# A mixture-of-experts layer behind latent attention: routing masks and running counts on GpSimd, ranking in two parts, scaling of routed rows after the sum of probabilities

## The chip, the cores and the metric

One core of one Trainium2 chip runs the whole program as a single launch. The metric is the time of that launch on the device in microseconds, the median of three runs. All traces here are of one profiled execution.

## The reference

Four layers follow one another on 2048 tokens (4 batches of 512) with 512 channels: attention over 64 latent positions per batch, a feed-forward layer, a second attention, and a mixture of experts. The change lies where the second attention and the routing of the mixture run together. Cut to what matters:

```python
x = x + _L1_xattn_ref(_layernorm(x), ctx, Wq, Wkv_expand, Wout)   # 16 heads, causal, softmax over 64
xf = _layernorm(x).reshape(-1, 512)                               # "routed rows"
logits = xf @ w_router.T                                          # 64 experts
top_vals, top_idx = jax.lax.top_k(logits, 4)
w_tok = softmax(top_vals)
order = argsort(top_idx.reshape(-1)); counts = bincount           # rank of each token in its expert's queue
tok_ec, w_ec = first 64 tokens of each expert, and their weights
combined.at[tok_ec].add(expert(xf[tok_ec]) * w_ec)  +  shared expert(xf)
```

The rank of a token in its expert's queue is the number of earlier tokens that chose the same expert. It needs, for each group of tokens, a mask (which experts each token chose) and a running count over all groups before.

## The kernel before, in words

The program has several blocks; the change is in the last one, `main_block`, which holds the feed-forward layer, the second attention and the mixture of experts. Each engine walks one list of units, `plan`, made by `main_plan`, and takes from it what concerns it, in that order. The order of the work on PE (TensorE), VectorE (DVE), ScalarE (ACT), GpSimd (POOL) and the DMA queue SP is therefore written out by hand in that list; semaphores do the rest.

The second attention runs in 32 steps: 4 batches of 2 halves of the heads by 4 tiles of 128 tokens. `step(g)` lists what step `g` does; units of later steps are worked on ahead. In the order of the list before:

- `r_scale`: VectorE scales a row tile that leaves the attention by its mean and deviation (`r_n`, a call of line 623). Its input comes from GpSimd (`rstd`, lines 617 and 619), which waits for VectorE's statistics (`r_stats`, lines 608 to 613) at the end of the step before.
- `s` of step g+3: PE makes the scores (`sc`), VectorE takes the maximum (`a_mx`, L1626) and subtracts it (`a_probs`, L1630).
- `p` of step g+1: PE turns the probabilities into a bank of `tb`, ScalarE and VectorE split them into a high part and a remainder, `a_pt_lo` (L1741).
- `soft` of step g+3: ScalarE the exponential, VectorE the sum (L1636) and its reciprocal (L1640), GpSimd the product (L1158).
- `x` (the next batch turned, split into `a_xt_lo`), `res` (VectorE adds the attention's output to the rows), `v` of step g (PE, 12 matrix products into `acc`), `w` (PE, L1319, values folded with the output weights; VectorE splits off `a_v`), `q` (PE, 12 products, split off `a_q_lo`).

The units of `routing(g)` follow each step, and handle two row tiles at a time (`HALF = 2`), so that each batch has a first and a second choice:

- `rl`: PE makes the logits (L1339); VectorE finds the four best (`choose`, to L1676): it writes `r_hot`, one mark for each token, choice and expert, adds those marks up to the mask (`r_mask`, L1667 and L1671), and adds the mask to the running count (`r_msum`, `r_seen`, L1674 and L1676). GpSimd writes the token numbers into a payload (L1168).
- `r_exp`, `rc`, `r_w` one step later: ScalarE the exponential of the best logits; PE counts by products with the mask (`cumulate`, L1350 to L1353); VectorE multiplies the marks with the counts, sums, and marks the slot (`rank`: `r_ranked`, `r_rankk`, `r_slothot`); then `weigh` (`r_esum`, `r_erc`, `r_w`); GpSimd writes the weights into the payload (L1174).
- `rt` one step later: PE makes the table of slots (L1363).

Two banks of `tb` serve all these units of PE in turn (`TURNS`): a unit may start only when the unit two places earlier has had its bank read, on VectorE or ScalarE (`FREED`).

After the last step a tail finishes the routing of the last two pairs of tiles between units of the shared expert, gathers rows (GpSimd's DMA), and runs 32 pairs of experts. Weights come through seven buffers; a buffer's next load (SP, L973 to L977) waits for the products that read it.

Of the kernel before, what the change touches and what calls it, by code (L numbers as in the profile page):

```python
# [22 lines left out]
ALU = mybir.AluOpType  # L23
# [4 lines left out]
NB, S, D = 4, 512, 512  # L28
# [598 lines left out]
def main_plan():  # L627
# [40 lines left out]
    def step(g):  # L668

        out = []  # L670
        n = g - ST - 2
        if n >= 0 and n % M < ST:
            out.append(("r_scale", n // M, n % M))
# [4 lines left out]
        if g + 3 < STEPS:  # L678
            out.append(("soft", *divmod(g + 3, M)))
        for b in range(1, NB):  # L680
            out += [("x", b, k) for k, lag in enumerate((-1, 0, 1, 2)) if g == (b - 1) * M + lag]
        if g >= 1 and (g - 1) % M >= ST:
            out.append(("res", *divmod(g - 1, M)))
# [21 lines left out]
    def routing(g):  # L705
        out = []
        for lag, kinds in ((4, ("rt",)), (3, ("r_exp", "rc", "r_w")), (2, ("rl",)), (1, ("rx",)), (0, ("r_stats",))):
# [37 lines left out]
def main_block(nc, d, semaphores, ident, row_consts, x1, x2, sums_d, xn_d):  # L745
# [140 lines left out]
    with ExitStack() as ctx:  # L886
# [218 lines left out]
        def _(pool):  # L1105
# [27 lines left out]
            for u in plan:  # L1133
# [28 lines left out]
                elif kind == "rl":  # L1162
                    n = 2 * u[1] + u[2]
                    pool.wait_ge(hot_done, n + 1)
                    if n >= 1:
                        pool.wait_ge(t_full, full(("rt", (n - 1) // 2, (n - 1) % 2)))
# [442 lines left out]
        def _(dve):  # L1609
# [32 lines left out]
            def choose(u):  # L1642
# [17 lines left out]
                else:  # L1660
                    dve.wait_ge(pay_done, n * 2)
                dve.tensor_tensor(hot[:, :, :, :],
# [3 lines left out]
                dve.wait_ge(hot_done, n + 1)  # L1666
                dve.tensor_tensor(mask2[:, :, :, :], hot[:, 0::2, :, :], hot[:, 1::2, :, :], ALU.add).then_inc(mask2_done, 1)  # L1667
                dve.wait_ge(mask2_done, n + 1)
                if n >= 1:
                    dve.wait_ge(t_full, full(("rc", (n - 1) // 2, (n - 1) % 2)))  # L1670
                dve.tensor_tensor(mask[:, :, :], mask2[:, 0, :, :], mask2[:, 1, :, :], ALU.add).then_inc(mask_done, 1)  # L1671
                if n + 1 < 2 * NB:
                    dve.wait_ge(mask_done, n + 1)
                    dve.tensor_tensor(mask_sum[:, :], mask[:, 0, :], mask[:, 1, :], ALU.add).then_inc(msum_done, 1)  # L1674
                    dve.wait_ge(msum_done, n + 1)
                    dve.tensor_tensor(seen[:, (n + 1) % 2, :], seen[:, n % 2, :], mask_sum[:, :], ALU.add)\  # L1676
                        .then_inc(seen_done, 1)
# [10 lines left out]
            def rank(u):  # L1688
# [6 lines left out]
                dve.tensor_reduce(rank_k[:, :, :], ranked[:, :, :, :], AX, ALU.add).then_inc(rankk_done, 1)  # L1695
# [214 lines left out]
```

## Time and profile before

| | |
|---|---|
| median of three runs | 1642.64 us (1640.85 to 1645.42) |
| profiled execution | 1639.59 us, its span 1637.6 |
| busy share of the span | PE 89%, VectorE 42%, ScalarE 23%, GpSimd 22% |
| granted PE clock, mean over the execution | 0.947 of full speed |
| second attention with routing | about 850 to 1150 us from the span's start |
| mixture of experts | from about 1190 us on |

A clock of 1.00 is 2.4 GHz and 0.50 is 1.2 GHz; a value between says that a stretch holds parts of both. Waits of an engine are given with the instruction that ended them. PE's busy time is no measure of its speed, so its waits and its clock are read, not its share.

### The profile page before, as it was taken

What the parts mean: (1) busy time and instruction counts of PE and PEld (TensorE: products, weight loads), DVE (VectorE), ACT (ScalarE), POOL (GpSimd) and SP (SyncE); (2) the same over time, 40 slices, a digit from 0 to 9 for tenths busy, and PEclk for the clock granted to TensorE, in tenths of its full rate; (3) what the DMA queues carried; (4) which work ended last, traced back from release to release, by engine and by line L of the source; (5) the groups of instructions that cost most, each with busy time, mean ns of one, the idle gap of its engine ahead of it and who ended that gap; (6) DMA issues with size and microseconds to landing.
All of it is one profiled execution on the core that took longest, in us unless ns stands there. A gap on an engine that the chain in (4) does not pass through costs nothing.

```text
span 1637.6 us, 18550 instructions
## 1 busy us (share of the span) xinstructions
PE 1461.5 (89%) x7000; PEld 1025.8 (63%) x7000; DVE 693.7 (42%) x1328; ACT 369.3 (23%) x659; POOL 357.2 (22%) x382
## 2 busy tenths in 40 slices
PE   5849999995999999999989888998899999999980
PEld 4527888884888888887766666666544444444430
DVE  3336566553544325226346776767511111111114
ACT  3322222221432221222322222222211111111110
POOL 1001111110222424215412321222212222222210
PEclk9988999996998999999999989999999999999995
DMA  7967333534321101001112320234679999999968
GB/s 223 365 221 180 84 97 96 117 103 145 114 71 58 52 1 58 20 27 39 52 32 85 135 84 20 78 135 166 274 275 396 399 394 397 399 395 396 400 242 312
DMA packets 121298, 292.17 MB, mean 178 GB/s; under 512 B 19200, under 2 KB 36608, under 8 KB 121216
## 3 DMA queue, kind: packets, MB, share of 16 engines
q1 hardware_dynamic: 96368, 240.44, 41.2%
q10 hardware_dynamic: 17680, 33.82, 5.5%
q0 software_dynamic: 7168, 16.78, 4.2%
q8 instruction: 55, 0.90, 0.2%
q14 instruction: 27, 0.22, 0.0%
HBM read 240.41 MB, written 50.59 MB: 178 GB/s over the span
## 4 chain that ended last, share of the span: by engine, by line
PE 50%; DVE 11%; SPq 6%; DMA 5%; issue 2%; POOL 2%; ACT 1%; DVEq 0%; POOLq 0%; ACTq 0%
PE sc L1408 7%; PE tb L102 5%; PE tb L103 4%; PE tb L104 4%; PE acc L102 4%; PE acc L104 4%; PE acc L103 4%; PE acc L1429 4%; PE acc L1386 3%; SPq L974 2%; SPq L977 2%; PE acc L1382 2%; PE sc L102 2%; PE sc L104 2%; PE sc L103 2%
## 5 line engine op out<-in xcount | busy, mean ns | idle before, releaser
L1109 POOL TENSOR_TENSOR f_h_lo<-f_h,f_h_hi 128x512 fp32r<-128x512 f32 x64 | 83.0, 1297 | 311.0 <-ACT f_h_hi L1531 311.0
L1843 DVE TENSOR_TENSOR e_h<-e_sg,sc 128x384 f32<-128x384 f32 x32 | 17.7, 554 | 240.1 <-PE sc L1408 240.1
L1753 DVE TENSOR_TENSOR f_h<-f_relu 128x512 f32<-128x512 f32 x64 | 53.5, 835 | 134.2 <-ACT f_relu L1527 128.9
L102 PE MATMUL tb<-f_xt_hi,up_hi 128*128 128x512 f32 x256 | 105.3, 411 | 3.3 <-DVE a_kbd L1784 2.2
L103 PE MATMUL tb<-f_xt_hi,up_lo 128*128 128x512 f32 x256 | 103.8, 405 | 0.0
L104 PE MATMUL tb<-f_xt_lo,up_hi 128*128 128x512 f32 x256 | 103.1, 403 | 0.0
L102 PE MATMUL acc<-dn_hi,f_h_hi 128*128 128x512 f32 x256 | 100.1, 391 | 0.5 <-POOL f_h_lo L1109 0.5
L104 PE MATMUL acc<-dn_lo,f_h_hi 128*128 128x512 f32 x256 | 99.7, 389 | 0.0
L103 PE MATMUL acc<-dn_hi,f_h_lo 128*128 128x512 f32 x256 | 99.6, 389 | 0.0
L1429 PE MATMUL acc<-e_wd,e_ht 128*64 128x512 f32 x384 | 89.5, 601 | 8.2 <-DVE e_ht L1846 8.2
L1408 PE MATMUL sc<-e_wg,e_xgt 128*64 128x384 f32 x512 | 88.3, 487 | 3.8 <-DMA e_wu<-in_L_ffn_w_up 2.9
L97 POOL TENSOR_TENSOR e_carriers<-ident 1x1 f32<-1x1 f32 x64 | 23.8, 371 | 310.4 <-ACT e_y L1601 306.5
L1408 PE MATMUL sc<-e_wu,e_xgt 128*64 128x384 f32 x512 | 88.1, 486 | 0.0
L1531 ACT CAST f_h_hi<-f_h 128x512 fp32r<-128x512 f32 x64 | 39.8, 621 | 192.1 <-PE acc L104 135.3
L453 POOL TENSOR_TENSOR a_probs<-a_probs,a_rc 128x512 f32<-128x512 f32 x32 | 33.4, 1043 | 182.9 <-DVE a_rc L580 182.9
L1408 PEld LDWEIGHTS sc<-e_wg,e_xgt 128*64 128x64 f32 x512 | 37.2, 137 | 56.4 <-issue 53.1
L1527 ACT ACTIVATE f_relu<-tb 128x512 f32<-128x512 f32 x64 | 38.2, 597 | 139.5 <-PE tb L104 139.4
L1408 PEld LDWEIGHTS sc<-e_wu,e_xgt 128*64 128x64 f32 x512 | 37.7, 137 | 44.9 <-issue 41.9
L102 PEld LDWEIGHTS tb<-f_xt_hi,up_hi 128*128 128x128 f32 x256 | 50.7, 198 | 15.0 <-DVE a_kbd L1784 3.0
L1158 POOL TENSOR_TENSOR a_probs<-a_probs,a_rc 128x512 f32<-128x512 f32 x32 | 33.4, 1043 | 117.1 <-DVE a_rc L1640 117.1
L1601 ACT ACTIVATE e_y<-acc,e_sweight 128x512 f32<-128x512 f32 x32 | 22.0, 687 | 161.5 <-PE acc L1429 161.5
L104 PEld LDWEIGHTS tb<-f_xt_lo,up_hi 128*128 128x128 f32 x256 | 50.6, 198 | 11.2
(243 smaller groups left out, 3334.4 us busy)
## 6 DMA issues: line engine op xcount, KB each, us to landing
e_wg<-in_L_ffn_w_gate SPq DMA_DIRECT2D x64, 768.0 KB, 18.3
e_wu<-in_L_ffn_w_up SPq DMA_DIRECT2D x64, 768.0 KB, 20.1
e_wd<-in_L_ffn_w_down SPq DMA_DIRECT2D x64, 768.0 KB, 19.2
v_hi_d<-f_v2hi ACTq DMA_DIRECT2D x16, 512.0 KB, 4.6
v_lo_d<-f_v2lo ACTq DMA_DIRECT2D x16, 512.0 KB, 6.0
a_v_hi<-v_hi_d SPq DMA_DIRECT2D x16, 512.0 KB, 6.6
a_v_lo<-v_lo_d SPq DMA_DIRECT2D x16, 512.0 KB, 10.2
o_parts<-sums_d SPq DMA_DIRECT2D x16, 512.0 KB, 7.7
```

Source lines behind the costliest of these rows:

```text
L102: pe.matmul(out, l_hi, r_hi, start=first, stop=False)
L103: pe.matmul(out, l_lo, r_hi, start=False, stop=False)
L104: return pe.matmul(out, l_hi, r_lo, start=False, stop=last)
L453: pool.tensor_tensor(probs[:, n % NPR, :, :], probs[:, n % NPR, :, :], rc[:, n % 2, :].unsqueeze(2).to_broadcast([P, HH, L]), ALU.mult).th ...
L1109: pool.tensor_tensor(h_lo[:, c % 2, :], h_f[:, :], h_hi[:, c % 2, :].bitcast(F32), ALU.subtract)\
L1158: pool.tensor_tensor(pr, pr, rc[:, n % 2, :].unsqueeze(2).to_broadcast([P, GH, L]), ALU.mult)\
L1386: mm = pe.matmul(out, ws[:, k, i * P:(i + 1) * P], rxt[b][:, k, :], start=(k == 0), stop=(k == KT - 1))
L1408: mm = pe.matmul(out[c, 0:EI], xgt[:, q % 2, k, c], weights[(2 * q + j) % NSLOT][:, k, :], start=(k == 0), stop=(k == KT - 1))
L1429: mm = pe.matmul(yb[c, :], ht[:, t, c], wd[(2 * q + j) % NSLOT][:, t, :], start=(t == 0), stop=(t == IT - 1))
L1527: act.activation(relu[:, :], bank(u), ACT.Relu).then_inc(t_act, 1)
L1531: act.copy(h_hi[:, c % 2, :], h_f[:, :]).then_inc(h_hi_done, 1)
L1753: dve.tensor_tensor(h_f[:, :], relu[:, :], relu[:, :], ALU.mult).then_inc(h_done, 1)
```

## The change

The four additions that make the mask and the running count go from VectorE (`choose`) to GpSimd, ahead of its payload. `rank` is cut: its last operation, `r_slothot`, becomes `slot_columns` and runs after `weigh`. `r_exp` and `rc` go from the end of the routing units of a step into the step itself, ahead of `res` and `v`; `r_scale` goes from the head of the step to behind `soft`. In the tail, whose list is written out, only the two changes inside the units apply.

```diff
@@ -668,17 +668,20 @@
     def step(g):
 
         out = []
-        n = g - ST - 2
-        if n >= 0 and n % M < ST:
-            out.append(("r_scale", n // M, n % M))
         if g + 3 < STEPS:
             out.append(("s", *divmod(g + 3, M)))
         if 0 <= g + 1 < STEPS:
             out.append(("p", *divmod(g + 1, M)))
         if g + 3 < STEPS:
             out.append(("soft", *divmod(g + 3, M)))
+        n = g - ST - 2
+        if n >= 0 and n % M < ST:
+            out.append(("r_scale", n // M, n % M))
         for b in range(1, NB):
             out += [("x", b, k) for k, lag in enumerate((-1, 0, 1, 2)) if g == (b - 1) * M + lag]
+        n = g - ST - 4
+        if n >= 0 and n % M < ST and n % HALF == 1:
+            out += [(kind, n // M, n % M // HALF) for kind in ("r_exp", "rc")]
         if g >= 1 and (g - 1) % M >= ST:
             out.append(("res", *divmod(g - 1, M)))
         if g >= 0:
@@ -704,7 +707,7 @@
 
     def routing(g):
         out = []
-        for lag, kinds in ((4, ("rt",)), (3, ("r_exp", "rc", "r_w")), (2, ("rl",)), (1, ("rx",)), (0, ("r_stats",))):
+        for lag, kinds in ((4, ("rt",)), (3, ("r_w",)), (2, ("rl",)), (1, ("rx",)), (0, ("r_stats",))):
             n = g - ST - 1 - lag
             if n >= 0 and n % M < ST and n // M < NB:
                 b, st = divmod(n, M)
@@ -1162,6 +1165,19 @@
                 elif kind == "rl":
                     n = 2 * u[1] + u[2]
                     pool.wait_ge(hot_done, n + 1)
+                    pool.tensor_tensor(mask2[:, :, :, :], hot[:, 0::2, :, :], hot[:, 1::2, :, :], ALU.add)\
+                        .then_inc(mask2_done, 1)
+                    pool.wait_ge(mask2_done, n + 1)
+                    if n >= 1:
+                        pool.wait_ge(t_full, full(("rc", (n - 1) // 2, (n - 1) % 2)))
+                    pool.tensor_tensor(mask[:, :, :], mask2[:, 0, :, :], mask2[:, 1, :, :], ALU.add).then_inc(mask_done, 1)
+                    if n + 1 < 2 * NB:
+                        pool.wait_ge(mask_done, n + 1)
+                        pool.tensor_tensor(mask_sum[:, :], mask[:, 0, :], mask[:, 1, :], ALU.add).then_inc(msum_done, 1)
+                        pool.wait_ge(msum_done, n + 1)
+                        pool.wait_ge(seen_done, n + 1)
+                        pool.tensor_tensor(seen[:, (n + 1) % 2, :], seen[:, n % 2, :], mask_sum[:, :], ALU.add)\
+                            .then_inc(seen_done, 1)
                     if n >= 1:
                         pool.wait_ge(t_full, full(("rt", (n - 1) // 2, (n - 1) % 2)))
                     t = u[1] * ST + u[2] * HALF
@@ -1659,22 +1675,11 @@
                     dve.wait_ge(c_ld, 96)
                 else:
                     dve.wait_ge(pay_done, n * 2)
+                    dve.wait_ge(mask2_done, n)
                 dve.tensor_tensor(hot[:, :, :, :],
                                   eid[:, :].unsqueeze(1).unsqueeze(1).to_broadcast([P, TOPK, HALF, NE]),
                                   idx_f[:, :, :].rearrange("p i k -> p k i").unsqueeze(3)
                                   .to_broadcast([P, TOPK, HALF, NE]), ALU.is_equal).then_inc(hot_done, 1)
-                dve.wait_ge(hot_done, n + 1)
-                dve.tensor_tensor(mask2[:, :, :, :], hot[:, 0::2, :, :], hot[:, 1::2, :, :], ALU.add).then_inc(mask2_done, 1)
-                dve.wait_ge(mask2_done, n + 1)
-                if n >= 1:
-                    dve.wait_ge(t_full, full(("rc", (n - 1) // 2, (n - 1) % 2)))
-                dve.tensor_tensor(mask[:, :, :], mask2[:, 0, :, :], mask2[:, 1, :, :], ALU.add).then_inc(mask_done, 1)
-                if n + 1 < 2 * NB:
-                    dve.wait_ge(mask_done, n + 1)
-                    dve.tensor_tensor(mask_sum[:, :], mask[:, 0, :], mask[:, 1, :], ALU.add).then_inc(msum_done, 1)
-                    dve.wait_ge(msum_done, n + 1)
-                    dve.tensor_tensor(seen[:, (n + 1) % 2, :], seen[:, n % 2, :], mask_sum[:, :], ALU.add)\
-                        .then_inc(seen_done, 1)
 
             def weigh(n):
                 dve.wait_ge(e_done, n + 1)
@@ -1693,6 +1698,8 @@
                                   .to_broadcast([P, TOPK, HALF, NE]), ALU.mult).then_inc(t_dve, 1)
                 dve.wait_ge(*FREED[u])
                 dve.tensor_reduce(rank_k[:, :, :], ranked[:, :, :, :], AX, ALU.add).then_inc(rankk_done, 1)
+
+            def slot_columns(n):
                 dve.wait_ge(rankk_done, n + 1)
                 if n >= 1:
                     dve.wait_ge(t_full, full(("rt", (n - 1) // 2, (n - 1) % 2)))
@@ -1818,6 +1825,7 @@
                     choose(u)
                 elif kind == "r_w":
                     weigh(2 * u[1] + u[2])
+                    slot_columns(2 * u[1] + u[2])
                 elif kind == "rc":
                     rank(u)
                 elif kind == "rt":
```

VectorE, around the first choice of the first batch and the step after it, before (`a_mx` and `a_probs` are the maximum and the difference of `s`, `r_x_bn` and `r_x_mv` the statistics of a row tile):

```order
L1662 TENSOR_TENSOR r_hot<-r_eid,r_idxf 128x512
L1667 TENSOR_TENSOR r_mask_3444<-r_hot 128x256
L1671 TENSOR_TENSOR r_mask<-r_mask_3444 128x128
L1674 TENSOR_TENSOR r_msum<-r_mask 128x64
L1676 TENSOR_TENSOR r_seen<-r_seen,r_msum 128x64
L608 BN_STATS r_x_bn<-a_xr 128x6
L97 TENSOR_TENSOR r_x_carrier<-ident 1x1
L613 BN_AGGR r_x_mv<-r_x_bn 128x2
L623 TENSOR_SCALAR r_n<-a_xr,r_x_mv,r_x_rs 128x512
L1626 TENSOR_REDUCE a_mx<-sc 128x8
L1630 TENSOR_TENSOR a_probs<-sc,a_mx 128x512
L1741 TENSOR_TENSOR a_pt_lo<-tb,a_pt_hi 128x512
```

and with the change:

```order
L1679 TENSOR_TENSOR r_hot<-r_eid,r_idxf 128x512
L608 BN_STATS r_x_bn<-a_xr 128x6
L97 TENSOR_TENSOR r_x_carrier<-ident 1x1
L613 BN_AGGR r_x_mv<-r_x_bn 128x2
L1642 TENSOR_REDUCE a_mx<-sc 128x8
L1646 TENSOR_TENSOR a_probs<-sc,a_mx 128x512
L1748 TENSOR_TENSOR a_pt_lo<-tb,a_pt_hi 128x512
L1652 TENSOR_REDUCE a_sm<-a_probs 128x8
L1656 RECIPROCAL a_rc<-a_sm 128x8
L623 TENSOR_SCALAR r_n<-a_xr,r_x_mv,r_x_rs 128x512
L1748 TENSOR_TENSOR a_xt_lo<-tb,a_xt_hi 128x512
L1696 TENSOR_TENSOR r_ranked<-r_hot,tb 128x512
```

The four mask operations are gone from VectorE, and `r_n` stands behind the reciprocal, ahead of `a_xt_lo`.

GpSimd at the same place, with the change (before, the payload L1168 followed `a_probs` directly):

```order
L1161 TENSOR_TENSOR a_probs<-a_probs,a_rc 128x512
L1168 TENSOR_TENSOR r_mask_3444<-r_hot 128x256
L1173 TENSOR_TENSOR r_mask<-r_mask_3444 128x128
L1176 TENSOR_TENSOR r_msum<-r_mask 128x64
L1179 TENSOR_TENSOR r_seen<-r_seen,r_msum 128x64
L1184 TENSOR_TENSOR r_payload<-r_hot,r_tid 128x8x64
L617 TENSOR_TENSOR r_x_ve<-r_x_mv,row_consts 128x1
```

The mask operations stand between the product of the probabilities and the payload, and `rstd` (L617) behind them.

PE, in the step that counts after a second choice (the products into `acc` are `v`, those with `r_seen` and `r_mask` the counting), with the change; before, the five rows of the counting stood behind `v` and `w` (`a_wo,a_vbd`):

```order
L1310 MATMUL tb<-ident,a_probs 128x128 x4
L1366 MATMUL tb<-r_seen,r_ones 128x64
L1369 MATMUL tb<-r_mask,r_before 128x64
L1366 MATMUL tb<-r_seen,r_ones 128x64
L1368 MATMUL tb<-r_mask,r_ones 128x64
L1369 MATMUL tb<-r_mask,r_before 128x64
L102 MATMUL acc<-a_v_3413,a_pt_hi 128x512
L103 MATMUL acc<-a_v_3413,a_pt_lo 128x512
```

The counting, with its waits for the mask and for a bank, now comes before the twelve products of `v`.

## Rows read from the trace of the kernel before

**Rows 1.** The chain that ended last: start us, us, what.

```profile
1442.58 5.18 PE sc L1408 x32
...
1543.04 25.31 DMA e_wu<-in_L_ffn_w_up
```

**Rows 2.** Stretches: us, each engine's busy us, PEclk, DMA share, GB/s.

```profile
926.00:1140.00 214.00, 189.49 (x949) 142.59 (x948) 153.26 (x348) 56.05 (x102) 47.07 (x60) 0.93 0.24 85
930.00:934.00 4.00, 3.28 (x8) 2.65 (x9) 2.72 (x6) 1.10 (x2) 1.05 (x1) 0.57 0.01 2
...
960.80:967.60 6.80, 5.50 (x21) 3.85 (x22) 5.33 (x12) 2.05 (x5) 1.56 (x2) 0.51 0.21 77
...
1170.00:1180.00 10.00, 10.00 (x36) 5.82 (x35) 3.69 (x10) 2.09 (x3) 1.56 (x2) 0.87 0.28 117
```

**Rows 3.** PE's waits from 926 to 1146: us in total, times, longest.

```profile
PE tb L1319 <- DVE a_pt_lo L1741: 6.0, 5, 3.0
PE tb L102 <- DVE a_pt_lo L1741: 6.0, 4, 2.3
PE tb L1350 <- DVE a_pt_lo L1741: 4.0, 4, 2.0
PE tb L1327 <- DVE a_v L1741: 3.0, 4, 1.2
PE tb L1294 <- DVE a_v L1741: 2.1, 4, 0.7
PE tb L1327 <- DVE a_xt_lo L1741: 0.9, 2, 0.5
...
PE tb L1363 <- POOL r_payload L1174: 0.3, 1, 0.3
```

**Rows 4.** The timeline around two choices of the first batch: start us, us, what.

```profile
953.99 0.69 DVE L1662 TENSOR_TENSOR r_hot<-r_eid,r_idxf 128x512 f32<-128x512 f32 x1
954.72 0.42 DVE L1667 TENSOR_TENSOR r_mask<-r_hot 128x256 f32<-128x256 f32 x1
...
955.06 0.48 PE L102 MATMUL acc<-a_v,a_pt_hi 128*128 128x512 f32 x1
...
955.18 1.01 DVE L1671 TENSOR_TENSOR r_mask<-r_mask 128x128 bf16<-128x128 f32 x1
...
956.56 0.69 DVE L608 BATCH_NORM_STATS2 r_x_bn<-a_xr 128x6 f32<-128x512 f32 x1
...
958.56 0.55 DVE L623 TENSOR_SCALAR r_n<-a_xr,r_x_mv,r_x_rs 128x512 f32<-128x512 f32 x1 [1.03 <-POOL r_x_rs L619]
959.02 0.68 DVE L1626 TENSOR_REDUCE a_mx<-sc 128x8 f32<-128x512 f32 x1
...
960.34 0.68 DVE L1741 TENSOR_TENSOR a_pt_lo<-tb,a_pt_hi 128x512 fp32r<-128x512 f32 x1
...
979.84 0.48 PE L102 MATMUL acc<-a_v,a_pt_hi 128*128 128x512 f32 x1
...
979.93 0.69 DVE L1662 TENSOR_TENSOR r_hot<-r_eid,r_idxf 128x512 f32<-128x512 f32 x1
```

**Rows 5.** Groups by line on GpSimd: busy us, mean ns, idle before.

```profile
L1109 POOL TENSOR_TENSOR f_h_lo<-f_h,f_h_hi 128x512 fp32r<-128x512 f32 x64 | 83.0, 1297 | 311.0 <-ACT f_h_hi L1531 311.0
...
L1117 POOL TENSOR_TENSOR f_y<-f_y,f_gamma 128x512 f32<-128x512 f32 x16 | 24.2, 1511 | 1.7 <-DVE f_y L623 1.7
...
L617 POOL TENSOR_TENSOR r_x_ve<-r_x_mv,row_consts 128x1 f32<-128x1 f32 x16 | 3.0, 190 | 52.1 <-DVE r_x_mv L613 52.1
```

**Rows 6.** The timeline of VectorE at 749 and in the tail.

```profile
749.85 1.36 DVE L623 TENSOR_SCALAR a_xl<-a_xl,a_x_mv,a_x_rs 128x512 f32<-128x512 f32 x1
...
1167.10 0.69 DVE L1699 TENSOR_TENSOR r_slothot<-r_eid,r_rankk 128x512 f32<-128x512 f32 x1
1167.71 0.15 DVE L1681 TENSOR_REDUCE r_esum<-r_e 128x2 f32<-128x8 f32 x1
...
1170.72 0.29 DVE L1671 TENSOR_TENSOR r_mask<-r_mask 128x128 bf16<-128x128 f32 x1
```

## The prediction

> **What bounds the kernel now.** I read the page first: PE is the busiest engine by far, so time goes where PE stands still or runs slowly. Then the chain that ended last: until the piece at 1442.58 it runs through PE, after it through the weight transfers of the last block, the last of which is waited for 25.31 us from 1543.04 on [rows 1]. Does a gain in the attention block reach the end, then? The stretches say yes: at 1170 to 1180 the DMA engines are at 0.28, the seven weight buffers being full [rows 2]. The next transfer waits until an expert's buffer has been read, so the tail as a whole starts with the first expert, and what comes earlier there comes earlier at the end, one for one.
>
> The change works in the second attention block, 926 to 1140. PE's waits there stand in one view: eleven lines, 24.4 us in all, of which the seven shown make 22.3, nearly all on VectorE's `a_pt_lo` and its neighbours [rows 3]. To these comes the clock: a mean of 0.93 over 214 us is 0.07 x 214 = 15.0 us lost at the lower of its two levels (1.2 against 2.4 GHz). It is lost in six stretches, most right after a long wait: 930 to 934 at 0.57 costs 1.7 us, 960.8 to 967.6 at 0.51 costs 3.3 [rows 2]. Waits and lost clock make 39.4 us; the rest is work that stays the same.
>
> **Routed rows' scaling, moved.** At a step's head `r_n` waits 1.03 us for GpSimd and takes another 0.46 until the next start, with `a_mx` and `a_pt_lo` behind it [rows 4]: 1.49 us ahead of what PE waits for. Behind the sum of probabilities its input is long there. From the four waits before `q` (L102) this takes 1.49 each, so 6.0 becomes about 1.0; together with the masks it takes all 6.0 before `w` (L1319) [rows 3]. Now `r_n` stands ahead of `a_xt_lo`, so the waits on that one stay.
>
> **Masks on GpSimd.** VectorE loses four operations in each of six choices, 954.72 to 956.56, 1.84 us [rows 4]. On GpSimd the trace has no such shape. Bounds: 0.19 us, an addition of one column, and 1.51, `f_y` at 512 columns while VectorE disturbs it; in proportion between 190 ns at 1 column and 1297 at 512 [rows 5] I take 0.74 for 256 columns, 0.47 for 128, 0.33 for each 64, with 0.08 between. The mask is then ready 1.37 us after `r_hot` ends (bounds 0.5 and 3.2). The whole series of 2.2 us and the payload behind it hold up GpSimd's next `rstd`, which `r_n` now needs later anyway.
>
> **Counting ahead of the values.** This gives time back. PE now waits for the mask before `v`, almost 3 us of work that used to hide it. In a second choice PE reaches this place at 979.84; `r_hot` ends at 979.93 + 0.69 = 980.62, the mask is ready at 981.99: a wait of 2.15, three times [rows 4]. In the first choices of two batches the bank must be free too; it is that of `p`, which `a_pt_lo` reads. From `r_hot`'s end at 954.68, 0.97 for the statistics (956.56 until `r_n` begins to wait at 957.53) and 2.00 from `a_mx` to the end of `a_pt_lo` give 957.65, against PE at 955.06: 2.59, twice [rows 4]. In the third batch no `x` stands between, so the bank is another's and the mask alone leaves about 1.0. Six new waits, 12.6 us. They replace what stood later in those steps: the 4.0 before the counting (L1350) and nearly all of the 3.0 and 2.1 on `a_v` [rows 3], since `ranked` now runs while `v` does. The statistics' carrier, one element with two inputs, may meet a mask on GpSimd; at worst it waits out the 0.74, I take 0.2, three times: 0.6.
>
> **Ranking in two parts** only puts `r_slothot` behind the weights. In the tail the payload waits for the weights and PE for the payload, and the weights begin (`r_esum`) 0.61 us after `r_slothot` does [rows 6]; in the other order these 0.6 are gained. `r_exp` ahead of a cast on ScalarE costs nothing, since that engine works 56 of 214 us [rows 2]; without that cover an operation as short as `r_esum`'s 0.15 [rows 6], six times, would be 0.9.
>
> **The sum.** Waits after: `q` 1.0, `a_v` 0.4, small ones that stay 2.5, new ones 12.6, carrier 0.6: 17.1, against 24.4, saves 7.3. Clock after: five new waits over 2 us, each a single one with dense work behind it as at 930 [rows 2], at 1.7 each: 8.5; one more stretch that followed small waits only, 1.7: 10.2 against 15.0, saves 4.8. Tail 0.6. Together 12.7 us. The profiled execution took 1639.59 (its span of 1637.6 and 2.0 around it), 3.05 under the median of the runs, 1642.64; 12.7 off give 1626.9 for it and **1629.9** for the median.
>
> **Rivals.**
> *The clock stays up.* If the new waits do not lower it, the saving is 7.3 + 15.0 + 0.6 = 22.9: 1619.7. For it: they are fewer and stand apart, in a block with less waiting around them. Against it: 2.2 us is about the length that lowered it at 930 [rows 2, 3]. Chance 0.14.
>
> *GpSimd holds `r_n`.* The last steps of the mask took 1.01 us on VectorE beside the payload and 0.29 without it [rows 4, 6]; a scaling of the same form as `r_n`, `a_xl` at 749.85, took 1.36 beside GpSimd [rows 6], where `r_n` takes 0.55. In its new place `r_n` runs beside GpSimd's product of probabilities, which the reciprocal releases too. If GpSimd gets there first, `r_n` costs 0.81 more; it stands ahead of an `a_xt_lo` that PE waits for in six steps: 4.9 given back, a saving of 7.8, 1634.8. Against it: VectorE's queue has `r_n` directly behind the reciprocal, and `r_mask` at 954.72, first in the same race, was not held (0.42) [rows 4]. The Trainium skill, GPSIMD Engine Reference, 1. Specifications, says that GpSimd shares its SBUF interfaces with VectorE and contends with instructions in a two-port mode or with two SBUF inputs. By that rule this case comes out at 1634.8, and the two rows of `r_mask` agree with it. Chance 0.18.
>
> *Little is left.* Both at once: `r_n` held, and as much clock lost as before: 7.3 - 4.9 + 0.6 = 3.0, 1639.6. For it: 24.4 us of waits [rows 3] do not explain all of the slow stretches, so their number need not follow the waits. Against it: both must happen. Chance 0.14.
>
> *The mask comes late: slower.* If each GpSimd operation takes the 1.51 of `f_y` [rows 5], the mask is ready 3.18 us after `r_hot`. The three second choices wait 1.81 longer, so does the third batch's first, the other two 0.22: 7.7 more, waits of 24.8. Six long waits at 3.3 of clock each, as at 960.8 [rows 2], make 19.8. That is 44.6 against 39.4, and in the tail the first mask comes some 1.6 after PE's unit, 1.0 net: 6.2 slower, 1648.8. It decides where the six waits, their clock included, cost more than (39.4 - 4.5) / 6 = 5.8 us each. Against it: the operations have at most half of `f_y`'s columns. Chance 0.08.
>
> **How the numbers follow.** The forecast has 0.46; its own range is 1625 to 1635. The rivals have 0.14, 0.18, 0.14 and 0.08. What differs by less than 0.3%, 4.9 us, a measurement of this kernel can't tell from no change: faster means under 1637.7. Faster: 0.46 + 0.14 + 0.18 = 0.78; same 0.14; slower 0.08. The range runs from 1621, which cuts half of the first rival off, to 1640, the third, and leaves out about 0.15. Masks at the lower bound would save some 3 us more, which lies within it.
>
> **What would show it.** Before `q` and `w`, PE's waits on `a_pt_lo` fall from 12.0 us to under 1.5; at the counting, now ahead of `v`, stand six waits, five of 2.1 to 2.6 and one of about 1.0. `r_mask` on GpSimd takes about 0.74 and 0.47. `r_n` stays at 0.55; at 1.0 or more the second rival holds. The clock over the block is at about 0.95, and the first expert's products start some 12 us earlier. The prediction is wrong if the block shortens and the end does not follow, if the waits at the counting pass 3.5 us, or if the clock loss grows.

## The result, and the profile after

The changed kernel takes 1622.0 us in the median of four executions (1613.5 to 1626.5), against 1642.1 for the kernel before: a ratio of 0.9868, interval 0.9825 to 0.9912. Six more executions, taken later beside another kernel, gave 1619.9 and 0.9856 (0.9819 to 0.9893). The sign was forecast, the size was not: 1629.9 had been predicted, and the result lies some 8 to 10 us below that, below the forecast's own range of 1625 to 1635. The profiled execution took 1621.11, its span 1619.3.

TensorE's (PE's) waits in the same stretch of the program, each engine line with what it waited for, us in total, times, longest:

```profile
PE tb L1366 <- issue: 7.2, 4, 2.0
PE tb L1366 <- DVE a_pt_lo L1748: 4.5, 2, 2.2
PE tb L1343 <- DVE r_n L623: 3.2, 1, 3.2
PE tb L102 <- DVE a_pt_lo L1748: 0.7, 1, 0.7
PE tb L1343 <- DVE a_xt_lo L1748: 0.7, 2, 0.4
PE tb L1310 <- DVE a_q_lo L1748: 0.7, 3, 0.2
PE tb L1220 <- DVE a_xl L623: 0.5, 2, 0.3
```

L1366 is the counting, now ahead of `v`: six waits, 11.7 us, where 12.6 were forecast ("issue" is the wait for the mask, which the view does not name). The 12.0 us before `q` and `w` [rows 3] have shrunk to 0.7. The wait on `r_n` belongs to the tail. Without it 14.3 us are left, against 24.4.

The clock, by stretches (us, each engine's busy time, PEclk, DMA share, GB/s):

```profile
926.00:1122.00 196.00, 180.93 (x960) 135.01 (x959) 145.75 (x328) 57.44 (x103) 60.92 (x85) 0.99 0.26 91
...
953.00:957.00 4.00, 3.60 (x14) 2.95 (x15) 3.64 (x7) 0.99 (x3) 2.38 (x4) 0.57 0.00 0
...
1024.00:1031.00 7.00, 4.75 (x25) 3.11 (x24) 6.23 (x12) 1.97 (x5) 4.12 (x8) 1.00 0.00 0
```

0.99 stands where 0.93 stood [rows 2]: some 2 us are lost in the block, not 15. One of the six waits was followed by a slow stretch (953 to 957). The wait at 1024, of the same 2.25 us at the same place of the next batch, was not. So a wait of one length has no fixed price in clock, not even at one place.

VectorE, GpSimd and PE around the first choice of the first batch (start us, us, what):

```profile
949.84 0.69 DVE L1679 TENSOR_TENSOR r_hot<-r_eid,r_idxf 128x512 f32<-128x512 f32 x1
950.61 0.73 POOL L1168 TENSOR_TENSOR r_mask<-r_hot 128x256 f32<-128x256 f32 x1 [3.59 <-DVE r_hot L1679]
951.42 0.45 POOL L1173 TENSOR_TENSOR r_mask<-r_mask 128x128 bf16<-128x128 f32 x1
951.95 0.30 POOL L1176 TENSOR_TENSOR r_msum<-r_mask 128x64 bf16<-128x64 bf16 x1
...
952.66 0.68 DVE L1748 TENSOR_TENSOR a_pt_lo<-tb,a_pt_hi 128x512 fp32r<-128x512 f32 x1
953.40 0.24 PE L1366 MATMUL tb<-r_seen,r_ones 128*128 128x64 bf16 x1 [2.25 <-DVE a_pt_lo L1748]
953.66 0.78 PE L102 MATMUL acc<-a_v,a_pt_hi 128*128 128x512 f32 x1
954.44 1.04 POOL L1161 TENSOR_TENSOR a_probs<-a_probs,a_rc 128x512 f32<-128x512 f32 x1
954.55 1.22 DVE L623 TENSOR_SCALAR r_n<-a_xr,r_x_mv,r_x_rs 128x512 f32<-128x512 f32 x1 [0.19 <-POOL r_x_rs L619]
```

The masks take 0.73 and 0.45, as estimated (0.74, 0.47). In the first-choice step of each of the first three batches GpSimd's product starts just ahead of `r_n`, which then takes 1.22 instead of 0.55 [rows 4]. This is the mechanism of the second rival, but it costs PE nothing at this place.

In the tail PE's waits read:

```profile
1135.71 0.72 PE L1343 MATMUL tb<-ident,r_n 128*128 128x128 f32 x4 [3.15 <-DVE r_n L623]
...
1150.83 3.29 PE L1379 MATMUL tb<-r_payload,r_slothot 128*64 128x128 f32 x16 [2.22 <-POOL r_payload L1190]
1162.43 1.93 PE L1379 MATMUL tb<-r_payload,r_slothot 128*64 128x128 f32 x16 [0.75 <-POOL r_payload L1190]
1172.81 2.48 PE L1424 MATMUL sc<-e_wg,e_xgt 128*64 128x384 f32 x14 [0.91 <-DVE e_xgt L1846]
```

The two payload waits sum to 2.97, before to 3.04: the 0.6 forecast for the cut did not come. The first expert's first product starts at 1172.81, before at 1191.05; the span is 18.3 shorter, so what came earlier there did come earlier at the end, one for one.

### The profile page after: what moved, and what is told of

It is laid out like the page before. It is cut to its first block, busy times and chain, and to the rows that moved or that the text cites. A ratio compares the mean times of both kernels' runs of the same rounds, so it can differ in the third digit from the quotient of the medians.

```text
span 1619.3 us, 18550 instructions
## 1 busy us (share of the span) xinstructions
PE 1454.1 (90%) x7000; PEld 1019.8 (63%) x7000; DVE 681.6 (42%) x1298; ACT 370.3 (23%) x659; POOL 374.3 (23%) x412
## 4 chain that ended last, share of the span: by engine, by line
PE 53%; DVE 7%; SPq 7%; DMA 5%; issue 2%; POOL 2%; ACT 1%; POOLq 0%; DVEq 0%; ACTq 0%
PE sc L1424 7%; PE tb L102 5%; PE acc L102 5%; PE acc L104 5%; PE acc L103 5%; PE tb L104 4%; PE tb L103 4%; PE acc L1445 3%; PE acc L1402 3%; SPq L977 3%; SPq L980 2%; PE sc L102 2%; PE sc L104 2%; PE sc L103 2%; PE acc L1398 2%
## 5 line engine op out<-in xcount | busy, mean ns | idle before, releaser
L1424 PE MATMUL sc<-e_wg,e_xgt 128*64 128x384 f32 x512 | 88.3, 487 | 4.3 <-DMA e_wu<-in_L_ffn_w_up 3.4
L453 POOL TENSOR_TENSOR a_probs<-a_probs,a_rc 128x512 f32<-128x512 f32 x32 | 33.5, 1046 | 182.8 <-DVE a_rc L580 182.8
L103 PEld LDWEIGHTS tb<-f_xt_hi,up_lo 128*128 128x128 f32 x256 | 51.0, 199 | 10.6
```

The lines of the kernel that those rows point to most:

```text
L103: pe.matmul(out, l_lo, r_hi, start=False, stop=False)
L453: pool.tensor_tensor(probs[:, n % NPR, :, :], probs[:, n % NPR, :, :], rc[:, n % 2, :].unsqueeze(2).to_broadcast([P, HH, L]), ALU.mult).th ...
L1424: mm = pe.matmul(out[c, 0:EI], xgt[:, q % 2, k, c], weights[(2 * q + j) % NSLOT][:, k, :], start=(k == 0), stop=(k == KT - 1))
```

## Splitting the time: full clock and lost clock

Every execution comes with its span and its mean granted clock. Span times clock is what the span would be at the full clock; the rest is lost clock. This is bookkeeping, not a cause: a slow stretch that lies inside a wait for a transfer costs nothing, and the clock has three digits, 0.8 us either way. It is useful all the same, as the first part hardly moves from execution to execution. Over 58 executions of the kernel before it is 1547 to 1555, while the lost clock goes from 80 to 104. Nearly all spread of this kernel is clock.

| kernel | executions | median us | ratio to before | full clock, mean | lost clock, mean |
|---|---|---|---|---|---|
| before | 58 | 1643.1 | 1 | 1550.7 | 91.0 |
| changed | 4 and 6 | 1622.0, 1619.9 | 0.9868 (0.9825 to 0.9912), 0.9856 (0.9819 to 0.9893) | 1544.8 | 74.3 |
| scale_only | 4 | 1623.2 | 0.9888 (0.9855 to 0.9921) | 1543.5 | 79.1 |
| masks_only | 10 | 1639.3 | 0.9980 (0.9952 to 1.0009) | 1549.4 | 88.3 |
| count_only | 10 | 1647.4 | 1.0026 (1.0003 to 1.0048) | 1557.6 | 87.4 |
| count_after_v | 4 | 1622.2 | 0.9901 (0.9863 to 0.9938) | 1535.6 | 84.2 |
| late_count | 6 | 1617.3 | 0.9855 (0.9818 to 0.9893) | 1538.6 | 78.4 |
| x_first | 6 | 1614.4 | 0.9817 (0.9785 to 0.9850) | 1536.7 | 75.8 |
| filled | 12 | 1642.0 | 0.9995 (0.9969 to 1.0022) | 1562.2 | 78.9 |
| after_filled | 6 | 1618.9 | 0.9857 (0.9828 to 0.9886) | 1546.2 | 70.9 |
| x_first_filled | 6 | 1609.4 | 0.9790 (0.9763 to 0.9816) | 1536.9 | 71.0 |

The change saves 5.9 us at the full clock and 16.7 of lost clock. The means of lost clock are uncertain by about 1 to 3 us each (standard error over the executions), those at the full clock by about 1.

The traces show where in the program the clock is lost (half of the time that a stretch spends at the lower level). Ahead of 840 us, where the change touches nothing, the 13 profiled executions lose between 42 and 55 us: this part of the spread has nothing to do with the kernel compared. From 926 us to the first expert's first product they lose 17.0 us in before, masks_only and count_only; 8.5 in scale_only and count_after_v; 6.8 in filled; 5.1 in late_count and rank_whole; 3.4 in the changed kernel and x_first; 1.7 in the changed kernel's second trace and after_filled; nothing in x_first_filled. So the traces bear out that the change takes lost clock out of its own block. Each is of one execution, and stands beside the means, not in their place.

## The experiments: one part at a time

Theories 1 to 3 were formed on the profile above and are spelled out in the first expectation; theory 5 was formed on the runs of this section (there is no theory 4).

**The scaling alone** (units of `step`):

```diff
-        n = g - ST - 2
-        if n >= 0 and n % M < ST:
-            out.append(("r_scale", n // M, n % M))
         if g + 3 < STEPS:
             out.append(("s", *divmod(g + 3, M)))
...
             out.append(("soft", *divmod(g + 3, M)))
+        n = g - ST - 2
+        if n >= 0 and n % M < ST:
+            out.append(("r_scale", n // M, n % M))
```

> The kernel before, with r_scale alone moved behind soft. Theory 1 (the moved scaling and the masks on GpSimd take TensorE's waits away, and the clock stays up once they are few; the early counting only costs): waits before q (L102) on a_pt_lo fall from 6.0 us to about 1, those before w from 6.0 to about 1.5, all waits of the block from 24.4 to 13 or 14, lost clock from 15 to 7 to 10: 1624 to 1630 us. Theory 2 (the early counting is what took the waits and the lost clock away): at most 5 us below the kernel before, 1637 or more. Theory 3 (every wait near 2 us lowers the clock, the changed kernel's profile was a lucky one): waits as in theory 1, clock loss 12 or more: about 1630.

Measured: 0.9888, nearly the whole gain of the change: 7.2 us at the full clock, 12 of lost clock. PE's waits (of its profile, in the view of the first fence):

```profile
PE tb L1319 <- DVE a_pt_lo L1741: 2.8, 2, 1.4
PE tb L1350 <- DVE a_pt_lo L1741: 2.8, 4, 0.8
...
PE tb L102 <- DVE a_pt_lo L1741: 1.9, 2, 1.2
```

The waits before `q` fell from 6.0 to 1.9, those before `w` to 2.8 [rows 3]. Theory 2 falls: the early counting does not carry the gain.

**The masks alone** (the four additions go from `choose` to GpSimd as in the change; scaling, counting and ranking as before):

```diff
                 elif kind == "rl":
                     n = 2 * u[1] + u[2]
                     pool.wait_ge(hot_done, n + 1)
+                    pool.tensor_tensor(mask2[:, :, :, :], hot[:, 0::2, :, :], hot[:, 1::2, :, :], ALU.add)\
+                        .then_inc(mask2_done, 1)
...
```

> The kernel before, with the masks and running counts alone moved to GpSimd (scaling at the step's head, counting late, ranking whole). Theory 1: 1.84 us come off VectorE ahead of a_pt_lo in six steps; the waits before w fall by 4 to 5 us, the sum from 24.4 to 18 or 19, clock loss from 15 to 10 or 12: 1631 to 1636 us. Theory 2: within 3 us of the kernel before, 1639 or more, since the mask then comes later to a counting that already waits. Theory 3: waits as in theory 1, the clock as before: about 1636.

Measured: 0.9980, no difference: 1639.3 us, where theory 1 had expected 1631 to 1636 and theory 2 1639 or more. The waits before the counting shrank, those before `w` grew from 6.0 [rows 3] to:

```profile
PE tb L1332 <- DVE a_pt_lo L1743: 8.2, 6, 3.2
```

VectorE's group of `r_n` from 926 to 1140 (busy us, mean ns, idle before it), and then one instance in its timeline, show why:

```profile
L623 DVE TENSOR_SCALAR r_n<-a_xr,r_x_mv,r_x_rs 128x512 f32<-128x512 f32 x12 | 6.6, 547 | 18.4 <-POOL r_x_rs L619 18.4
```

```profile
959.33 0.55 DVE L623 TENSOR_SCALAR r_n<-a_xr,r_x_mv,r_x_rs 128x512 f32<-128x512 f32 x1 [3.11 <-POOL r_x_rs L619]
```

In the trace of before the same group stands idle for 12.2 us; where it waited 1.03 [rows 4] it now waits 3.11. What VectorE no longer does itself GpSimd does ahead of the `rstd` that VectorE waits for at the head of the step. The masks pay only once the scaling has left that place: with it moved, masks and cut ranking together (late_count below) bring the full-clock time 4.9 below that of the scaling alone.

**The early counting alone** (masks on VectorE, scaling at the head):

```diff
+        n = g - ST - 4
+        if n >= 0 and n % M < ST and n % HALF == 1:
+            out += [(kind, n // M, n % M // HALF) for kind in ("r_exp", "rc")]
...
-        for lag, kinds in ((4, ("rt",)), (3, ("r_exp", "rc", "r_w")), (2, ("rl",)), (1, ("rx",)), (0, ("r_stats",))):
+        for lag, kinds in ((4, ("rt",)), (3, ("r_w",)), (2, ("rl",)), (1, ("rx",)), (0, ("r_stats",))):
```

> The kernel before, with r_exp and rc alone moved ahead of v and the ranking cut (masks on VectorE, scaling at the step's head). Theory 1: slower; the three second choices wait about 2.3 us for the mask and the first ones longer, up to 6, since statistics and scaling stand between on VectorE; the waits before q and w stay; 1645 to 1655 us. Theory 2: faster, about 1630. Theory 3: slower by the new waits and their clock, 1650 or more.

Measured: 1.0026, slower by about 4 us, as theory 1 had it: 6.9 more at the full clock. The counting waits 18.0 us:

```profile
PE tb L1353 <- DVE a_pt_lo L1746: 10.6, 2, 5.8
PE tb L1353 <- issue: 7.4, 4, 2.1
```

But theory 3, which had expected 1650 or more, fails on the clock: waits up to 5.8 us came in, and lost clock did not grow (87.4 in the mean; 17.0 from 926 us to the first expert, as in the trace of before).

**Counting behind `v`** (from the changed kernel; `w` follows it):

```diff
-        n = g - ST - 4
-        if n >= 0 and n % M < ST and n % HALF == 1:
-            out += [(kind, n // M, n % M // HALF) for kind in ("r_exp", "rc")]
...
         if g >= 0:
             out.append(("v", *divmod(g, M)))
+        n = g - ST - 4
+        if n >= 0 and n % M < ST and n % HALF == 1:
+            out += [(kind, n // M, n % M // HALF) for kind in ("r_exp", "rc")]
```

> The changed kernel, with r_exp and rc put right behind v and ahead of w. Theory 1: the six waits before the counting (11.7 us) vanish behind the 3 us of v; small waits of 1 to 2 us in all come back before w or on a_v; 9 to 12 us below the changed kernel: 1609 to 1614 us, clock over the block at 0.98 or more. Theory 2: the time of the changed kernel or more, 1620 to 1628. Theory 3: 1605 to 1612, with no slow stretch left in the block.

Measured: 1622.2 us, 9.2 less than the changed kernel at the full clock, as theory 1 expected, but 10 more of lost clock (uncertain by 3), so that no gain is left. Theory 3, too, had expected fewer slow stretches with fewer waits. The time is theory 2's, whose main claim had fallen with scale_only. PE's longest waits in the block are now these two groups:

```profile
PE tb L1335 <- DVE a_xt_lo L1748: 4.7, 2, 2.4
...
PE tb L1343 <- DVE r_ranked L1696: 1.7, 1, 1.7
```

They stand before `w` and `rx`, ahead of small products. In its trace the first of the two waits before `w` was followed by the full clock, the second and the one before `rx` by a slow stretch each, 3.4 us lost in all. So the trace puts only a part of the 10 us on these waits. From this came theory 5: a wait right ahead of the twelve products of `v` costs little clock, one among the small units `w`, `rx`, `rl` and the counting costs much.

## The experiments: where the clock goes

**The changed kernel again**, for its spread:

> The changed kernel itself, for the spread of its time and clock beside the next two. Of every execution the span times its granted clock is what it would take at the full clock, and the rest of the span is lost clock. So far the changed kernel has 1542 to 1547 us at the full clock and 66 to 78 lost, the kernel before 1548 to 1552 and 80 to 104. Theory 3 (the trace of the changed kernel was a lucky one; each wait has its price): the lost clock comes out nearer 85 over more executions, the median above 1627. Theory 5 (waits that stand ahead of the twelve products of v cost little clock, those among the small units w, rx, rl cost much): lost clock 70 to 80, median 1618 to 1624.

Measured: 1619.9 us, lost clock 74.2 (64 to 85). The trace of after was not a lucky one. This second trace is of the slowest of the changed kernel's ten executions (1627.71 us). It has the same six waits of 1.26 to 2.25 us, and no lost clock in the block (stretch, busy times, PEclk, DMA share, GB/s):

```profile
926.00:1130.00 204.00, 188.84 (x1005) 141.00 (x1004) 150.47 (x337) 59.75 (x107) 64.53 (x88) 1.00 0.26 94
```

What makes it slow stands ahead of the block: there it loses 54.6 us before 840, the first trace 47.8.

**Counting late** (the changed kernel with `r_exp` and `rc` back among the routing units, the reverse of the diff of count_only):

> The changed kernel with r_exp and rc back among the routing units, behind v, w and q (masks on GpSimd, scaling moved and ranking cut as in the change). At the full clock it has none of the 11.7 us of waits ahead of v, and 3 to 6 us come back before w, rx and the counting: 1536 to 1541 us. Theory 1: lost clock as in the changed kernel, 75: about 1615. Theory 5: the waits stand among small units again, lost clock 80 to 88: 1618 to 1627, no better than the changed kernel in spite of fewer waits.

Measured: 6.2 us less than the changed kernel at the full clock, so this is what the early counting costs; lost clock 78.4 against 74.3, between the two theories, a difference about as large as its uncertainty (3). In time the two cannot be told apart (0.9855 and 0.9856 beside the same executions of before).

**Scaling behind `x`** (from count_after_v):

```diff
-        n = g - ST - 2
-        if n >= 0 and n % M < ST:
-            out.append(("r_scale", n // M, n % M))
         for b in range(1, NB):
             out += [("x", b, k) for k, lag in enumerate((-1, 0, 1, 2)) if g == (b - 1) * M + lag]
+        n = g - ST - 2
+        if n >= 0 and n % M < ST:
+            out.append(("r_scale", n // M, n % M))
```

> The kernel with the counting behind v, and with the scaling of routed rows moved once more, behind x. Its two waits of 2.4 us before w were on a_xt_lo behind an r_n that GpSimd held at 1.20 us: they fall to 1.1 each. At the full clock 1532 to 1534 us (the counting behind v alone had 1534 to 1537). Theory 1 and 3: lost clock falls with the waits, from 84 to 78 or less, time 1608 to 1614. Theory 5: the waits left stand among small units still, lost clock 80 to 85, time 1614 to 1619.

Measured: the two waits fell from 2.4 to 0.9 each, full clock 1536.7, a little above what was expected, lost clock 75.8, below what theory 5 had. 1614.4 us; against the changed kernel beside the same executions of before 0.4% less, with intervals that overlap. At the full clock it is no better than count_after_v (1536.7 against 1535.6): of the 2.9 us that left these two waits 2.4 came back before `rx`: 1.7 on `r_n`, which now comes later, and 0.7 on `r_ranked`.

```profile
PE tb L1343 <- DVE r_ranked L1696: 2.4, 3, 1.7
PE tb L1335 <- DVE a_xt_lo L1748: 1.8, 2, 0.9
PE tb L1343 <- DVE r_n L623: 1.7, 2, 0.8
```

**Waits filled** (the kernel before; the products' results are never read):

```diff
+    FILLS = {(6, "q"): 8, (7, "w"): 3, (9, "w"): 10, (9, "rx"): 3, (11, "rc"): 2, (12, "q"): 4, (14, "q"): 6, (15, "w"): 3,
+             (17, "w"): 2, (17, "rx"): 2, (19, "rc"): 2, (22, "q"): 3, (25, "rc"): 7, (25, "rx"): 4, (27, "rc"): 2}
...
+                elif kind == "fill":
+                    pe.wait_ge(s_free, u[1] + 3)
+                    for _ in range(u[2]):
+                        src = wq_hi if u[1] < 22 else rxt[0]
+                        pe.matmul(sc[:, u[1] % 2, :], src[:, 0, 0:P], src[:, 0, :], start=True, stop=True)
```

> The kernel before, with 61 extra products of 128x512 on TensorE (some 0.25 us each, 15 us in all, their results never read) put into 15 of the places where TensorE waits in the block: ahead of q in four steps, of w in four, of rx in three and of the counting in four. They use none of VectorE's time, so the waits are filled, not shortened. If the clock is lost because TensorE stands idle among small units (theories 1 and 5): lost clock from about 90 to 75 to 80, the part at the full clock 1550 to 1555, time 1627 to 1634. If the lost clock came from something else that the moved scaling changes (VectorE, GpSimd, chance of the execution): lost clock stays at 86 to 92, time 1640 to 1648.

Measured: lost clock 78.9, 12 less than before, and 11.5 more at the full clock, so 1642.0, no difference in time. The clock went the way of theories 1 and 5, the time did not: the products were longer than meant. The 16 that read the routed rows, recorded as 32, took 14.8 us (groups by line: busy us, mean ns):

```profile
L1470 PE MATMUL sc<-r_xt 128*128 128x512 f32 x32 | 14.8, 605 | 0.0
...
L1470 PE MATMUL sc<-a_wq_hi 128*128 128x512 f32 x45 | 12.8, 407 | 0.0
```

The stretch of the block in this kernel:

```profile
926.00:1140.00 214.00, 203.97 (x1017) 148.04 (x1017) 152.50 (x347) 55.63 (x102) 47.08 (x60) 0.98 0.23 83
```

The clock is 0.98, against 0.93 [rows 2], with VectorE's and GpSimd's work unchanged. So it is PE's own idleness that costs the clock here, not VectorE's or GpSimd's load: what is shown is that filling the waits gives the clock back.

**Filled waits ahead of `v`** (the changed kernel, same code of the fill):

```diff
+    FILLS = {(9, "rc"): 8, (11, "rc"): 7, (17, "rc"): 8, (19, "rc"): 7, (25, "rc"): 1, (27, "rc"): 2}
```

> The changed kernel with 33 extra products (results never read) put into its six waits ahead of the counting, 30 of 0.25 us and three of about 0.9, 10 of the 11.7 us. Theory 5 (a wait right ahead of the dense products of v costs hardly any clock, so there is nothing to give back): lost clock stays at 72 to 77 as in the changed kernel (74.4 over ten runs), part at the full clock 1544 to 1548, time 1617 to 1623. Theory 3 (each wait near 2 us has its price in clock, wherever it stands): lost clock falls by 6 to 10, to 64 to 68, time 1609 to 1614.

Measured: 1618.9 us, and 0.9857, the changed kernel's own ratio. Lost clock 70.9, 3.4 below the changed kernel's 74.3, itself uncertain by about 3: between the two theories, nearer to theory 5. In `filled`, whose waits of the block fell from 24.4 to 9.6 us, 12 us of clock came back; here 10 us of waits were filled for about 3. The traces say why: the changed kernel's own lose at most 1.7 us in the block, so there was little to give back. With the fill the block loses none:

```profile
926.00:1126.00 200.00, 194.52 (x1029) 145.64 (x1030) 147.94 (x333) 58.45 (x105) 62.02 (x87) 1.00 0.29 108
```

**Five waits filled in x_first**:

```diff
+    FILLS = {(9, "w"): 3, (17, "w"): 3, (25, "rx"): 1}
...
-    plan += [("r_scale", LAST, 2), ("res", LAST, M - 1), ("r_stats", LAST, 3), ("rx", LAST, 2), ("unit", 0),
+    plan += [("r_scale", LAST, 2), ("res", LAST, M - 1), ("r_stats", LAST, 3), ("fill", 32, 3), ("rx", LAST, 2), ("unit", 0),
...
-             ("r_w", LAST, 0), ("rl", LAST, 1), ("rt", LAST, 0), ("unit", 2), ("r_exp", LAST, 1), ("rc", LAST, 1),
+             ("r_w", LAST, 0), ("rl", LAST, 1), ("fill", 32, 2), ("rt", LAST, 0), ("unit", 2), ("r_exp", LAST, 1), ("rc", LAST, 1),
```

> The kernel with counting behind v and scaling behind x (1614.4 us, 1536.7 of it at the full clock), with 12 extra products put into its five longest waits left: 3, 3 and 1 ahead of w, w and rx in the block, 3 ahead of rx and 2 ahead of the table of slots in the tail. Theories 1 and 5: two slow stretches go that followed these waits, lost clock from 75.8 to 70 to 74, part at the full clock 1536 to 1539, time 1608 to 1613. Rival: the lost clock that is left in this kernel stands elsewhere (ahead of 850 us and at the end), so nothing changes: 1613 to 1617.

Measured: full clock as without the fill (1536.9), lost clock 4.8 less, 1609.4 us, ratio 0.9790, as expected. Its interval lies below that of the changed kernel with filled waits (0.9763 to 0.9816 against 0.9828 to 0.9886), but overlaps that of x_first (0.9785 to 0.9850), and the 4.8 us are uncertain by 2.4. The trace bears the gain out: the two slow stretches that x_first has from 926 us to the first expert's first product, at 1098 and 1150, worth 3.4 us, are gone.

```profile
926.00:1167.00 241.00, 231.53 (x1190) 167.20 (x1188) 170.18 (x400) 70.71 (x121) 77.27 (x111) 1.00 0.36 136
```

What is left of the lost clock stands ahead of 926 us and behind the first expert's start, where the expectation's rival had all of it.

**Ranking whole** (the changed kernel, one execution, read for the tail):

```diff
                     weigh(2 * u[1] + u[2])
-                    slot_columns(2 * u[1] + u[2])
                 elif kind == "rc":
                     rank(u)
+                    slot_columns(2 * u[1] + u[2])
```

> The changed kernel with the ranking whole again: r_slothot directly behind r_rankk, ahead of the weights. One look, for the tail alone. My prediction's step: the cut moves the weights 0.61 us ahead, so that without it TensorE's two waits for the payload in the tail (2.22 and 0.75 in the changed kernel) would be 2.8 and 0.75 or more. Rival: in the changed kernel r_slothot runs beside GpSimd's payload of the weights and stretches it (1.45 us against 1.06), which takes the 0.6 back: then the payload takes 1.06 again and the waits stay at 2.2 to 2.4.

The rival holds in what it says of the payload and of the two waits together; the first wait, 2.56, lies between its 2.2 to 2.4 and the prediction's 2.8. GpSimd's payload of the weights in this kernel, and in the changed one (one fence each, groups by line):

```profile
L1190 POOL TENSOR_TENSOR r_payload<-r_hot,r_w 128x512 f32<-128x512 f32 x8 | 8.5, 1060 | 32.8 <-DVE r_w L1690 32.8
```

```profile
L1190 POOL TENSOR_TENSOR r_payload<-r_hot,r_w 128x512 f32<-128x512 f32 x8 | 11.6, 1446 | 30.4 <-DVE r_w L1690 30.4
```

PE's two waits for it are 2.56 and 0.41 here, 2.97 in all, and 2.97 in the changed kernel (2.22 and 0.75). In the first choice of the tail the cut brings the weights 0.74 us nearer to `r_rankk`, and the payload, now beside `r_slothot`, takes 0.39 longer: the first wait shrinks by 0.34. In the second choice the cut brings them next to nothing, since VectorE then waits for ScalarE's exponential instead of working on `r_slothot`; the payload takes 0.39 longer all the same, and the second wait grows by 0.34. In the changed kernel:

```profile
1160.20 0.16 DVE L1686 TENSOR_REDUCE r_esum<-r_e 128x2 f32<-128x8 f32 x1 [0.60 <-ACT r_e L1593]
```

## Why the prediction was wrong in size

**Waits: right.** The sum put 24.4 down to 17.1. The profiled execution has 14.3 in the block, the six counting waits at 11.7 against 12.6. The statement on `q` and `w` held (0.7 us left of 12.0). At the full clock the change saves 5.9 over all executions, where 7.3 and 0.6 had been forecast, although the waits fell by 10.1. In part this is the bookkeeping: 2.8 us of the old waits lay in slow stretches, where they count half. The rest stays open.

**Clock: the step that failed.** The prediction read: "five new waits over 2 us, each a single one with dense work behind it as at 930 [rows 2], at 1.7 each: 8.5; one more stretch that followed small waits only, 1.7: 10.2 against 15.0, saves 4.8." Measured: instead of 10.2, some 2 us lost in the block in one trace and none in the other, 16.7 saved over all executions. The 12 us between 4.8 and 16.7 are more than the whole error of the forecast; the smaller saving at the full clock hid a part of them. One stretch after the wait at 930 had been taken for a price, and carried over to waits of the same length elsewhere. The runs show two things against that. The same wait at the same place is followed by a slow stretch in one trace and not in another (at 951 in the first trace of the changed kernel, at none of its six waits in the second). The Trainium skill, TensorE: Matmul & The Clock Gate, Part 1, says that the chip's watch on PE's activity runs on its own and does not start with the program; the two traces agree with that.

And the place matters. The table counts PE's waits over the profiles of all kernels here, those of 1.2 us or more in the block and three groups beside it (two waits before `rx`, of 1.22 and 1.26 right behind a counted one, are left out). A slow stretch counts as following when it began in the wait or within 3 us of its end:

| wait ahead of | length, us | slow stretch after it |
|---|---|---|
| `v` (counting moved ahead of it) | 1.26 to 2.25 | 3 of 21 |
| `w`, `rx`, late counting | 1.4 to 3.2 | 14 of 17 |
| `q` | 1.7 to 2.3 | 4 of 6 |
| `w` at 879 to 893, ahead of the block | 1.8 | 2 of 13 |
| `rx` in the tail, on `r_n` | 2.8 to 3.6 | 4 of 12 |
| the table of slots in the tail, on the payload | 2.2 to 2.6 | 12 of 12 |

In the block the lengths overlap, the shares do not. (The two longer waits ahead of `v` in count_only, 5.8 and 4.8, were both followed by one.) The 21 waits are few places seen again: six of the changed kernel in three traces, and three of count_only. And the last rows forbid a rule by the kind of unit: the wait of 1.8 before `w` at 881 stands in every trace and is seldom followed by a slow stretch. There PE's next products of `v` start 3 us after the wait, at 886.13; after the wait before `w` at 958 in the trace of before they start 7 us after it, at 968.07. Long waits are not the whole of it either: two of the six slow stretches of before in the block, at 944 and 1033, followed no wait of 1.2 us.

That filled waits return the clock is shown; that the waits ahead of `v` in the changed kernel were cheap is what this count and after_filled show, though the mean of after_filled came out between the theories. That they are cheap because they stand ahead of `v`, as theory 5 says, is not shown. Why they are cheap stays open. Dense products right behind it are not enough, since twelve products stand behind a wait ahead of `q` as well, and the prediction's one stretch at 930 was such a wait. What also stays open is whether the 4 us between the lost clock of late_count and the changed kernel is real.

**The first rival** ("the clock stays up", 1619.7, given a chance of 0.14) is what happened: the new waits did not lower the clock. That its reason is the right one (fewer waits, standing apart) fits the runs and is not shown. Its time is near by some luck: it counted 7.3, 15.0 and 0.6, and 5.9, 16.7 and nothing were measured. Its chance was put too low on the strength of that one row.

**The second rival's** mechanism came in three steps (`r_n` at 1.22 us beside GpSimd's product), without its cost: PE's waits on `a_xt_lo` are 0.7 us in all, where the rival had 0.81 in each of six steps. The Trainium skill, GPSIMD Engine Reference, 1. Specifications, says that GpSimd shares its SBUF interfaces with VectorE; the 1.22 against 0.55 agrees with that. The held `r_n` mattered later, in count_after_v, where `w` waited on an `a_xt_lo` behind such an `r_n`.

**The tail: missed by 0.6.** The cut gains nothing there, as rank_whole shows.

**Parts.** The prediction saw that masks on GpSimd hold up the next `rstd`, and that a scaling moved back no longer minds. masks_only shows the other half: with the scaling at the step's head the delay takes back what the masks give. The early counting, costed as 12.6 of new waits against some 8.7 of old ones, is indeed a loss, of 6.2 at the full clock; the changed kernel is no faster than the same kernel without it.

## What to carry to other kernels

Split the time of each execution into a part at the full clock and lost clock before comparing kernels: the first is steady to a few us and shows a change of 5 us in a handful of executions, the second carries the spread. When TensorE must wait, look in more than one trace which waits are followed by a slow stretch, and remove those first, or fill them with products that nobody reads, sized to the wait; a longer fill costs what it gives. Do not carry the price of one wait over to others of its length. Work that goes from one engine to a helper is only off the path if the first engine no longer waits for what the helper does next.

## What the runs showed of the hardware

Lost clock of one and the same program differs by up to 24 us between executions (80 to 104 of some 1640), while the rest is the same within 8. Products whose result nobody reads returned 12 us of lost clock to the kernel before. And of 21 waits of TensorE of 1.26 to 2.25 us right ahead of the products of `v`, 18 were followed by the full clock, while 14 of 17 ahead of the small units of the same block were not; of 13 waits of 1.8 before `w` ahead of the block, 11 were followed by the full clock, too.
